# Attention stage of a transformer block: the score products of a token tile in one batch, its probability transposes and its products with V regrouped

## What was changed

The 128 score matmuls of a tile run in one batch ahead of its 48 products. The transposes of probability groups 0 and 1 run as a pair after product 30. Groups 2 and 3 are transposed as a pair after product 48, and then the 64 products with V run with no transposes between, each group with the sequence as the outer loop. On VectorE the clip of the first half of V moves behind the last two normalizations.

```diff
--- before.py
+++ after.py
@@ -619,30 +619,29 @@
                             last = nc.tensor.transpose(xps[2 + r][:, o * P:(o + 1) * P], ffn_b_nat[:, 4 * r + o, :], ident[:, :])
                     last.then_inc(fb_turned, 1)
 
-            def score(t, i, u, step):
-
-                if step >= 8:
-                    return
-                half, chunks = step // 4, (2 * (step % 4), 2 * (step % 4) + 1)
-                if step == 0:
-                    pe.wait_ge(q_loaded, 16 * t + 16)
-                    pe.wait_ge(k_loaded, 16 * t + 16)
-                    if isinstance(t, int) and t == 0:
-                        for w in range(2):
-                            pe.wait_ge(tr_ready[w], uses(V, 0) + 1)
-                    else:
-                        pe.wait_ge(scores_biased, 4 * t + 1)
-                if step == 4 and not (isinstance(t, int) and t == 0):
-                    pe.wait_ge(tr_ready[1 - u], uses(V, i + u) + 1)
-                for c in chunks:
-                    for g in (2 * half, 2 * half + 1):
-                        rows = slice(DH * g, DH * g + DH)
-                        for s in range(2):
-                            last = nc.tensor.matmul(xps[g][s * S:(s + 1) * S, c * S:(c + 1) * S],
-                                                    q_in[rows, c, s * S:(s + 1) * S], k_in[rows, c, s * S:(s + 1) * S],
-                                                    start=True, stop=True)
-                        if c == KC - 1:
-                            last.then_inc(scores_done, 1)
+            def scores_all(t, i, u):
+
+                pe.wait_ge(q_loaded, 16 * t + 16)
+                pe.wait_ge(k_loaded, 16 * t + 16)
+                if isinstance(t, int) and t == 0:
+                    for w in range(2):
+                        pe.wait_ge(tr_ready[w], uses(V, 0) + 1)
+                else:
+                    pe.wait_ge(scores_biased, 4 * t + 1)
+                    for w in range(2):
+                        pe.wait_ge(pT_ready[w], 2 * t + 1)
+                for half in range(2):
+                    if half and not (isinstance(t, int) and t == 0):
+                        pe.wait_ge(tr_ready[1 - u], uses(V, i + u) + 1)
+                    for c in range(KC):
+                        for g in (2 * half, 2 * half + 1):
+                            rows = slice(DH * g, DH * g + DH)
+                            for s in range(2):
+                                last = nc.tensor.matmul(xps[g][s * S:(s + 1) * S, c * S:(c + 1) * S],
+                                                        q_in[rows, c, s * S:(s + 1) * S], k_in[rows, c, s * S:(s + 1) * S],
+                                                        start=True, stop=True)
+                            if c == KC - 1:
+                                last.then_inc(scores_done, 1)
 
             def turn_probs(t, g):
                 pe.wait_ge(probs_ready, 4 * t + g + 1)
@@ -653,9 +652,10 @@
                                                scores[:, h:h + 2, :].rearrange("p h k -> p (h k)"), ident[:, :])
                 last.then_inc(pT_done, 1)
 
-            def turn_early(t, i, u, step):
-                if step in (9, 10):
-                    turn_probs(t, step - 9)
+            def turn_early(t, step):
+                if step == 2:
+                    turn_probs(t, 0)
+                    turn_probs(t, 1)
 
             def products(p, u, c, dst, cols, close, between=nothing):
 
@@ -673,14 +673,17 @@
             def main(p, t, i, u):
                 pe.wait_ge(act_hi_ready[u], uses(p, i) + 1)
                 pe.wait_ge(act_lo_ready[u], uses(p, i) + 1)
+                late = None
+                if p == V and not (isinstance(t, int) and t == 0):
+                    late = (t - 1, i + u - 1, 1 - u)
+                if p == O and isinstance(t, int) and t == 0:
+                    late = (NT - 1, PAIRS - 1, 1)
+                if late:
+                    scores_all(*late)
                 if p != F:
                     for c in range(2):
                         pe.wait_ge(acc_free[c], NT * p + t + 1)
-                        between = nothing
-                        if p == V and not (isinstance(t, int) and t == 0):
-                            between = partial((score, turn_early)[c], t - 1, i + u - 1, 1 - u)
-                        if p == O and isinstance(t, int) and t == 0:
-                            between = partial((score, turn_early)[c], NT - 1, PAIRS - 1, 1)
+                        between = partial(turn_early, late[0]) if late and c else nothing
                         last = products(p, u, c, acc[c][:, :], slice(c * 512, (c + 1) * 512), True, between)
                         if p != H:
                             last.then_inc(acc_done[c][u], 1)
@@ -734,17 +737,17 @@
 
                     def weigh_v(g):
                         pe.wait_ge(pT_ready[g % 2], 2 * t + g // 2 + 2)
-                        for n in range(4):
-                            hp = 4 * g + n
-                            for s in range(2):
+                        for s in range(2):
+                            for n in range(4):
+                                hp = 4 * g + n
                                 col = hp // 2 % 4 * P + s * S
                                 last = nc.tensor.matmul(xps[2 + hp // 8][S * (hp % 2):S * (hp % 2) + S, col:col + S],
                                                         v_bd[:, s, hp, :], pT_sb[:, g % 2, n, s * S:(s + 1) * S], start=True, stop=True)
                         last.then_inc(pT_used[g % 2] if g < 3 else turned[u], 1)
 
+                    turn_probs(t, 2)
+                    turn_probs(t, 3)
                     for g in range(4):
-                        if g > 0 and g < 3:
-                            turn_probs(t, g + 1)
                         weigh_v(g)
                     return
                 a, b = (0, 1) if p == H else (2 * u, 2 * u + 1)
@@ -1105,9 +1108,9 @@
                 bias_max(t, 2)
                 normalize(t, 1)
                 bias_max(t, 3)
-                clip(0)
                 normalize(t, 2)
                 normalize(t, 3)
+                clip(0)
                 clip(1)
 
             def main(p, t, i, u):
```

## The computation

```python
qkv = jnp.clip(jnp.einsum('bsd,ed->bse', hidden_states, w_qkv), -8.0, 8.0)
q, k, v = jnp.split(qkv, 3, axis=-1)
q = _layer_norm(q, q_ln_w, q_ln_b)
k = _layer_norm(k, k_ln_w, k_ln_b)
...
scores = jnp.einsum('bqhd,bkhd->bhqk', q, k) * scale
...
scores = jnp.where(causal[None, None], scores + bias[None], -jnp.inf)   # ALiBi bias
probs = jax.nn.softmax(scores, axis=-1)
attn = jnp.einsum('bhqk,bkhd->bqhd', probs, v).reshape(B, S, D)
return jnp.einsum('bsd,ed->bse', attn, w_out)
```

## Baseline

| what | before |
|---|---|
| median time | 1867.52 us (3 runs, 1863.38 to 1868.28) |
| span of the profiled execution | 1867.0 us |
| TensorE matmul busy | 1794.3 us (96%) |
| TensorE weight load busy | 1458.5 us (78%) |
| VectorE busy | 790.6 us (42%) |
| ScalarE busy | 695.7 us (37%) |
| GpSimd busy | 400.4 us (21%) |
| mean granted TensorE clock | 0.991 of full speed |

### Profiler output for the unedited kernel

One profiled execution on the slowest core, in us unless ns is written; L12 is line 12 of the kernel. 1 busy time (PEld: TensorE's weight loads), 2 busy tenths in 40 slices (PEclk: granted clock), 3 DMA queues, 4 the chain that ended last, 5 costly groups with the idle time before them and its releaser, 6 DMA issues.

```text
span 1867.0 us, 33703 instructions
## 1 busy us (share of the span) xinstructions
PE 1794.3 (96%) x11680; PEld 1458.5 (78%) x11681; DVE 790.6 (42%) x1493; ACT 695.7 (37%) x1260; POOL 400.4 (21%) x287
## 2 busy tenths in 40 slices
PE   6888999999999999999999999999999999999998
PEld 5666777777888888886677777788878888899998
DVE  5556666654333333335656665311112222223333
ACT  5556666663333333335444444322222222211110
POOL 0110101021221322142232222222111111133432
PEclk9999999999999999999999999999999999999999
DMA  8566656552332323244333333455652333343331
GB/s 293 173 207 242 216 199 216 203 177 68 112 112 90 113 101 112 94 128 122 108 102 121 103 102 103 147 199 181 195 162 79 107 86 101 86 152 122 118 118 68
DMA packets 149291, 258.61 MB, mean 139 GB/s; under 512 B 81833, under 2 KB 90025, under 8 KB 149229
## 3 DMA queue, kind: packets, MB, share of 16 engines
q1 hardware_dynamic: 149228, 257.76, 42.3%
HBM read 182.23 MB, written 75.50 MB: 138 GB/s over the span
## 4 chain that ended last, share of the span: by engine, by line
PE 71%; issue 12%; DVE 7%; DMA 4%; ACT 2%; POOL 2%; SPq 1%; ACTq 0%; POOLq 0%; DVEq 0%
PE acc L666 47%; PE acc L546 9%; PE wps L666 3%; DVE wc L1000 3%; PE xps L765 3%; POOL nat L1277 2%; PE wps L578 2%; PE xps L691 2%; DMA x_in<-in_x 1%; DMA x_tr<-xT_d 1%; DMA wc_raw<-in_L_cond_weight 1%; PE xps L587 1%; PE xps L741 1%; DMA xT_d<-x_tr 1%; DVE smax L1085 1%
## 5 line engine op out<-in xcount | busy, mean ns | idle before, releaser
L666 PE MATMUL acc<-w_hi,act_hi 128*128 128x512 f32 (+1 forms) x1536 | 603.3, 393 | 2.9 <-DVE w_lo L1044 1.8
L666 PE MATMUL acc<-w_lo,act_hi 128*128 128x512 f32 (+1 forms) x1536 | 594.5, 387 | 0.0
L666 PE MATMUL acc<-w_hi,act_lo 128*128 128x512 f32 (+1 forms) x1536 | 594.1, 387 | 0.0
L1247 POOL TENSOR_TENSOR act_lo<-act_raw,act_hi 128x1024 fp32r<-128x1024 f32 x96 | 229.9, 2395 | 993.2 <-ACT act_hi L861 993.2
L666 PEld LDWEIGHTS acc<-w_hi,act_hi 128*128 128x128 f32 x1536 | 288.5, 188 | 62.7 <-issue 5.9
L666 PEld LDWEIGHTS acc<-w_hi,act_lo 128*128 128x128 f32 x1536 | 288.3, 188 | 55.4
L666 PEld LDWEIGHTS acc<-w_lo,act_hi 128*128 128x128 f32 x1536 | 289.0, 188 | 50.4
L546 PE MATMUL acc<-wc,x_st 128*128 x1024 | 262.5, 410 | 18.5 <-DVE wc L1000 7.9
L546 PEld LDWEIGHTS acc<-wc,x_st 128*128 128x128 f32 x1024 | 194.9, 195 | 70.8 <-issue 30.4
L1119 DVE TENSOR_SCALAR nat<-acc 128x512 f32<-128x512 f32 x64 | 44.2, 691 | 245.7 <-PE acc L666 245.7
L861 ACT ACTIVATE act_hi<-act_raw 128x1024 fp32r<-128x1024 f32 x96 | 103.2, 1075 | 61.5 <-PE wps L719 61.2
(11 more groups left out here) (118 smaller groups left out, 2009.2 us busy)
## 6 DMA issues: line engine op xcount, KB each, us to landing
wc_raw<-in_L_cond_weight SPq DMA_DIRECT2D x64, 512.0 KB, 6.3
x_tr<-xT_d SPq DMA_DIRECT2D x48, 512.0 KB, 3.6
act_raw<-cT_d SPq DMA_DIRECT2D x48, 512.0 KB, 3.9
x_in<-in_x SPq DMA_DIRECT2D x16, 512.0 KB, 4.8
xT_d<-x_tr SPq DMA_DIRECT2D x16, 512.0 KB, 5.4
cT_d<-cT_sb SPq DMA_DIRECT2D x64, 128.0 KB, 1.9
w_raw<-in_L_attn_w_qkv SPq DMA_DIRECT2D x16, 512.0 KB
qT_d<-tr_sb SPq DMA_DIRECT2D x16, 512.0 KB, 2.9
```

The costliest lines, as they stand in the source:

```text
L666: last = nc.tensor.matmul(dst, a[:, u, k, :], w[:, k, cols], start=(k == 0 and n == 0), stop=(close and k == KC - 1 and n == 2))
L1247: nc.gpsimd.tensor_tensor(act_lo[:, u, :, :], act_raw[:, u, :, :], act_hi[:, u, :, :].bitcast(F32), ALU.subtract).then_inc(act_lo_ready[u], 1)
```

## On the chip

New time over old: 1.023, so slower.

The changed kernel takes 1911.24 us (median of 4 runs, 1902.83 to 1913.71), against 1865.57 us before in the same comparison: ratio 1.023, 95% interval 1.0205 to 1.0255, so about 43 us slower (the two medians lie 45.7 us apart). The prediction was 1896 us, with a range of 1880 to 1910; the measured median lies 1.2 us above that range.

A forecast was written before the change was run, and what follows sets the result against it. The prediction took TensorE's wait for a softmax held by GpSimd's order to bound each tile: 1.8 to 2.0 us mean loss over 15 to 16 tiles, 29 us, giving 1896 us, range 1880 to 1910.

The forecast's parts named there:

- The batch saves 2.2 us a tile on TensorE: Phase V: scores between products lengthen 16 products by about 4.7 us; one batch of 128 should take about 2.5 us.
- The softmax does not start sooner, as GpSimd holds it: GpSimd takes the activations' remainder first, free 7.2 us after tile start; group 1 ready at 13.6 us in either kernel.
- TensorE waits 3.7 us for group 1: TensorE reaches group 1's transposes after the batch and 30 products, at 9.9 us; group 1 is ready at 13.6 us.
- Behind the wait: eight transposes 1.0, 18 products 4.2, tail 3.9 to 4.0 us: After group 1 at 13.6 us, these durations make the new tile 22.8 us, 1.4 us more than before.
- The sum, 29 us: Mean loss 1.8 to 2.0 us a tile over 15 to 16 tiles; table-load tiles cost 1.2 us more.
- The way to the other side: Early scores pull the softmax chain forward, no TensorE wait at the pair, 2.3 us a tile gained, 1832 us; faster 0.12.

## Looking back

### Why the forecast of a slower kernel was right, and why its size was too small

The main cause of the measured outcome is the new place of the first pair of transposes, those of probability groups 0 and 1. It stands behind product 30, where TensorE stands idle for 3.3 us (up to 4.6 us in the six tiles with a table load of ScalarE; the others are called plain here) until the softmax has group 1 ready, and TensorE's granted clock is 0.50 behind that wait. Moving that pair alone in the kernel before made it 1.4% slower (1895.9 us); putting it back in the changed kernel brought 1911.2 us down to 1878.3 us. The batch of scores, the regrouped tail and the late clip are together no loss: with the softmax made earlier, by letting GpSimd subtract the maximum before it takes the remainder of the next activations, the changed kernel took 1828.9 us, against 1856.9 us for the kernel before with the same exchange.

The forecast was slower by 29 us, 1896 us in a range of 1880 to 1910; measured were 1911.2 us, 43 us slower. Direction, wait and the engine behind it were foreseen. The lower clock was not, and that the number came within 15 us is partly luck, as two misses of opposite sign went into it. Point by point:

- **The batch saves 2.2 us a tile on TensorE.** Right, and a little low: 128 scores took 2.25 us in one batch, and about 4.7 us spread between the products (a step with 16 scores 1.05 us, two products alone 0.47 us), so it saves 2.4 us.
- **The softmax does not start sooner, as GpSimd holds it.** Right. Group 1 was ready 13.6 us after the tile's start before and 13.4 us after, though the maximum of group 0 was there 2.6 us after the start instead of 5.7: GpSimd took the remainder of the activations first and was free for the subtractions at 7.1 to 7.3 us in both. With the two jobs exchanged group 1 was ready at 9.8 us, and the changed kernel fell from 1911.2 to 1828.9 us. The Trainium skill, "TensorE: Matmul & The Clock Gate", "Architectural detail: the array is 16× 32×32, not 1× 128×128", says that ScalarE and VectorE take their queues strictly first in, first out, and that so does GpSimd, on each of its processors. By that rule, a ready subtraction stays behind a remainder that still waits for its input, and the trace agrees: the maximum of group 0 was there at 1014.21, the subtraction began at 1018.66, at the end of the remainder.
- **TensorE waits 3.7 us for group 1.** Close. It arrived at 9.5 us, not 9.9 (the forecast put the batch at 2.9 us here and at 2.5 us elsewhere; it took 2.25), and group 1 was ready 3.9 us later. Of these it idled 0.98 + 2.33 = 3.3 us in a plain tile, up to 4.6 us with a table load, 57.2 us in all; the rest went into the transposes of group 0. The forecast's 15.0 us for the place of these transposes before is that of group 0; those of group 1 began at 15.95 us.
- **Behind the wait: eight transposes 1.0, 18 products 4.2, tail 3.9 to 4.0 us.** This step failed, in its durations. It priced them at full clock. They ran at a granted clock of 1.00 as long as TensorE was fed, but behind 3.00 us in which it had worked for 0.66 us only, the granted clock was 0.50 for 3.1 us: from 1025.86 to 1028.49 six products took 2.63 us instead of 1.40. With the wait filled by 13 useless products a tile the clock stayed at 1.00 in all tiles but the first, the kernel took 1883.2 us, and the attention stage, from the first score matmul to the first residual addition of phase O, 25.9 us less: that much of the 42.0 us by which the stage had grown was the clock. The Trainium skill, "TensorE: Matmul & The Clock Gate", "What's actually happening", says that the clock is gated by how busy TensorE has lately been, and that full speed has to be kept up by activity; the traces with the wait idle (0.50) and with it filled (1.00) agree.
- **The sum, 29 us.** Too small by 14 us. Without the clock, that is with the wait filled, the loss was 0.73%, 13.6 us (16.1 us in the stage), and not 29. A plain tile took 22.2 us instead of 22.8, mainly since only four of the eight transposes follow group 1 (those of group 0 run in the wait), which is 0.5 us. A tile with a table load took 23.6 us against a forecast of 22.8 + 1.2 = 24.0, but the forecast held it against the 21.4 us of a plain tile, and the kernel before takes 22.4 us for it: so it lost 1.2 us where 2.6 had been counted. Inside that tile group 1 was 0.9 us later than in a plain one and not 1.2, the products with V and the late pair of transposes took 3.6 us instead of 3.9 to 4.0, and eight transposes of a weight block, 0.9 us, had been left out. To the 16.1 us of the stage the clock added 25.9 us.
- **The way to the other side**, 1832 us if the early scores pulled the softmax forward, came near the number of another kernel: with GpSimd's two jobs exchanged the change took 1828.9 us.

The account closes over the attention stage. It grew by 42.0 us. TensorE idled 66.6 us in it instead of 8.4 (57.2 of them ahead of its transposes) and the clock cost 25.9 us, so its own work must have shrunk by 58.2 + 25.9 - 42.0 = 42.1 us, 2.6 us for each of 16 tiles. The batch alone is 2.4 of them in a plain tile; the rest is left by this subtraction, to the regrouped tail among others, and not measured by itself.

What stays open: why the clock fell behind a wait of 2.26 us in three tiles of the kernel before with only the pair moved, stayed at 1.00 behind the same wait in two others, and behind one of 2.47 us in the changed kernel with the pair put back; what VectorE's order costs, which has the bias and the maximum of group 2 ahead of the normalization of group 1; and half of the 10.6 us that the kernel before gains from the exchange on GpSimd.

### What to carry to other kernels

Work that becomes cheaper on the busiest engine also arrives sooner at everything it waits for: for each wait behind a saving, find the engine that ends the chain there (here GpSimd, by an unrelated job ahead in its order) and ask whether it moves too. Shorten that chain first; the exchange of two jobs turned the same change from 2.3% slower into 2.2% faster, of which the exchange alone gives 0.6%. Price a new wait on TensorE at its length, and give the instructions behind it at half clock as an upper bound: here the clock cost 25.9 us, more than the 16.1 us that the wait cost net of what the batch saved, though not every wait brought it.

### What the runs showed of the hardware that was not expected

- In the changed kernel waits of 0.98 and 2.33 us with four transposes between were followed, in every tile without a table load, by a stretch at the lower clock, 0.50 over 3.1 us in the tile read; waits of 2.28 and 2.33 us by 0.50 over 4.3 us and 0.72 over the 3.0 us behind them. Useless products in the gaps kept it at 1.00 and made the kernel 1.5% faster.
- The drop is not a fixed price of a wait. In the kernel before with only the pair moved, the same wait of 2.26 us brought it in three tiles and not in two, which were 1.5 us shorter. In the changed kernel with the pair put back, waits of 2.47 and 0.54 us around four transposes left the clock at 1.00 for most of phase V, and it was 0.89 in the last 50 us; its eight executions spread from 1872.5 us (mean granted clock 0.990) to 1887.8 us (0.981):

```profile
1030.00:1070.00 40.00, 32.79 (x480) 26.42 (x482) 24.34 (x43) 16.40 (x29) 12.84 (x10) 1.00 0.28 82
1150.00:1200.00 50.00, 42.51 (x528) 34.33 (x528) 28.74 (x50) 21.03 (x35) 14.03 (x11) 0.89 0.24 86
```

- 128 small score matmuls (32 rows by 64 columns of the array, 64 elements wide) ran at one per 17.6 ns (2.25 us for 128) in a batch; between products the same 16 cost 0.59 us, 37 ns each.
